# Layer-0 attention: near key blocks spread through each query tile, side work on other units, bias products regrouped

**Profile.** The page is one execution under the profiler, slowest core; times in us unless marked ns, Lnnn a source line. Parts: engine busy times, 40 slices in busy tenths (PEclk is TensorE's granted clock), DMA queues, the critical chain, the costliest instruction groups (busy, mean ns, idle before and its releaser), DMA issues. The chain is left out here.

```text
span 4630.8 us, 70923 instructions; the slowest of 8 cores (4540.3 to 4630.8 us)
## 1 busy us (share of the span) xinstructions
PE 3913.3 (85%) x22970; PEld 1734.6 (37%) x22970; DVE 2288.0 (49%) x3904; ACT 2173.9 (47%) x2464; POOL 634.7 (14%) x801
## 2 busy tenths in 40 slices
PE   3788699999988999179477866786999999999999
PEld 1334233333333333034232323332444444444444
DVE  3555355565655555166675537661333433333333
ACT  2556387877777778011354535453222222222222
POOL 1000111212111121000334313441000000000000
PEclk8899799999999999589786978698999999999999
DMA  9776644555645463646510222114101101111100
GB/s 206 237 234 229 213 155 157 170 185 163 191 143 172 157 182 108 175 139 223 150 60 25 57 83 78 29 48 140 71 33 35 44 33 35 44 33 35 44 23 32
DMA packets 289177, 529.13 MB, mean 114 GB/s; under 512 B 102168, under 2 KB 193304, under 8 KB 273560
## 3 DMA queue, kind: packets, MB, share of 16 engines
q1 hardware_dynamic: 257080, 397.71, 27.4%
q0 software_dynamic: 31744, 126.89, 9.7%
HBM read 359.96 MB, written 178.20 MB: 116 GB/s over the span
## 5 line engine op out<-in xcount | busy, mean ns | idle before, releaser
L874 ACT ACTIVATE b_ex<-b_sc 128x1024 bf16<-128x1024 f32 x1024 | 995.5, 1036 | 276.2 <-PE b_sc L782 129.8
L804 PE MATMUL b_oo<-b_ex,b_v 128*128 128x512 bf16 (+4 forms) x2528 | 662.1, 349 | 45.7 <-DVE b_ea L945 27.1
L1988 PE MATMUL g_pgu<-g_wg,g_xq 128*128 128x512 fp8e4 x2048 | 485.5, 380 | 20.7 <-DMA g_wu<-h_wu 16.7
L2089 DVE TENSOR_TENSOR g_gu<-g_pgu,g_sg 128x512 f32<-128x512 f32 x256 | 176.6, 690 | 642.4 <-PE g_pgu L1988 642.3
L1988 PE MATMUL g_pgu<-g_wu,g_xq 128*128 128x512 fp8e4 x2048 | 484.6, 379 | 0.7 <-DVE g_gu L2089 0.7
L2050 ACT ACTIVATE g_sg<-g_pgu,g_sga 128x512 f32<-128x512 f32 x256 | 175.8, 687 | 633.7 <-PE g_pgu L1988 633.7
L2016 PE MATMUL g_pd<-g_wd,g_hT 128*128 128x512 fp8e4 x2048 | 450.0, 381 | 1.1 <-DVE g_hT L2067 1.1
L763 PE MATMUL b_sc<-b_q,b_k 64*128 64x512 bf16 (+3 forms) x2432 | 413.0, 356 | 28.4 <-DVE b_t L891 27.1
L2016 PEld LDWEIGHTS g_pd<-g_wd,g_hT 128*128 128x128 bf16 x2048 | 201.0, 98 | 244.7 <-issue 4.8
L1988 PEld LDWEIGHTS g_pgu<-g_wu,g_xq 128*128 128x128 bf16 x2048 | 200.6, 98 | 243.5 <-issue 2.8
L1988 PEld LDWEIGHTS g_pgu<-g_wg,g_xq 128*128 128x128 bf16 x2048 | 195.4, 98 | 234.5 <-issue 23.3
(11 more groups left out here) (229 smaller groups left out, 5749.4 us busy)
## 6 DMA issues: line engine op xcount, KB each, us to landing
h_t<-b_rsb SPq DMA_DIRECT2D x32, 768.0 KB, 5.6
b_t<-h_t SPq DMA_DIRECT2D x32, 768.0 KB, 8.4
a_x<-x SPq DMA_DIRECT2D x32, 512.0 KB, 9.9
q_w<-wg POOLq DMA_DIRECT2D x16, 1024.0 KB, 8.3
h_qk<-a_qk SPq DMA_DIRECT2D x64, 256.0 KB, 5.1
h_v<-a_v SPq DMA_DIRECT2D x16, 1024.0 KB, 16.3
q_w<-wu POOLq DMA_DIRECT2D x16, 1024.0 KB, 7.1
q_w<-wd POOLq DMA_DIRECT2D x16, 1024.0 KB, 7.6
```

The costliest lines, as they stand in the source:

```text
L804: ins = pe.matmul(o_[:, a:b], tab[:, ci * 192 + 64 * h:ci * 192 + 64 * h + 128], ex[u % NA][:, h * 512 + a:h * 512 + b], start=(ci == 0), ...
L874: a.activation(ex[u % NA][:], sc[u % 2][:], AT.Exp, scale=0.125).then_inc(ex_ok, 1)
L1988: ins = pe.matmul(pgu[bank][:], xqT[G % 2][:, k * 512 + r * 128:k * 512 + (r + 1) * 128], w_[:, k * INNER + c * 512:k * INNER + (c + 1) * ...
L2089: v.tensor_tensor(gu[:, c * 512:(c + 1) * 512], pgu[(2 * n + 1) % 4][:], sg[n % 3][:], ALU.mult).then_inc(gu_ok, 1)
```

**Timings so far.**

| what | before |
|---|---|
| median of three runs | 4647.43 us |
| the profiled execution, time and span of its slowest core | 4632.32 us, 4630.8 us |
| the other cores' spans | 4540.3 to 4613.3 us |
| first to last start of the exponential (line 874) | 582.5 to 1853.1 us |
| in 582 to 1854 us: busy PE, DVE, ACT | 1181.04, 707.22, 995.78 us |
| granted clock of that stretch | 0.97 |
| one exponential of 128x1024, median, and how many | 1024 ns, x1024 |

**Reference program.**

```python
idx = clip(pos[None, :] - pos[:, None], -20, 20) + 20     # 2048 x 2048
attn1 = einsum('bhqd,bhkd->bhqk', q, k)                   # 16 heads of 64
attn2 = einsum('bhqd,qkd->bhqk', q, rel_k[idx])
attn = softmax((attn1 + attn2) / sqrt(64))
w1 = einsum('bhqk,bhkd->bhqd', attn, v)
w2 = einsum('bhqk,qkd->bhqd', attn, rel_v[idx])
x = x + ((w1 + w2) @ Wo.T) * silu(ffn(xn))
```

**Modification.** It alters the order of the key blocks in each tile, the units to which side work is tied, the order of transfers in the SP queue, and the order of the bias products in a near unit. The near blocks come at places 2, 4, 7, 9, 12, 14 of a tile (tiles with six) or 2, 5, 8, 11, 14 (with five). In a near unit the two 128-wide products come first, then the 32-wide ones. The accumulation starts with the first unit of a tile and not with block 0.

```diff
+def spread(qt):
+    near = [ci for ci in range(NT) if window(qt, ci) is not None]
+    rest = [ci for ci in range(NT) if window(qt, ci) is None]
+    slots = (2, 4, 7, 9, 12, 14) if len(near) == 6 else (2, 5, 8, 11, 14)
+    return [near.pop(0) if i in slots else rest.pop(0) for i in range(NT)]
...
-    UN = [(qt, ci) for qt in range(4) for ci in range(NT)]
+    UN = [(qt, ci) for qt in range(4) for ci in spread(qt)]
...
-    FLIP_AT, REL_AT, BAND_AT = (16, 18), (20, 22, 24, 26), (34, 36, 38, 40)
-    INV_AT, FAR_AT, FILL_AT, FAR_TAB_AT = 12, 28, 42, (41, 15, 50)
+    FLIP_AT, REL_AT, BAND_AT = (16, 19), (21, 22, 24, 26), (35, 37, 38, 40)
+    INV_AT, FAR_AT, FILL_AT, FAR_TAB_AT = 20, 28, 42, (43, 22, 51)
...
-        W_AT = {6: (0, 0), 7: (0, 1), 8: (0, 2), 10: (1, 0), 11: (1, 1), 13: (1, 2), 29: (2, 0), 30: (2, 1), 31: (2, 2)}
+        W_AT = {3: (0, 0), 4: (0, 1), 6: (0, 2), 9: (1, 0), 10: (1, 1), 12: (1, 2), 29: (2, 0), 31: (2, 1), 33: (2, 2)}
...
-                        if v in (9, 14, 33):
-                            keep(3 * P + (9, 14, 33).index(v))
+                        if v in (8, 14, 36):
+                            keep(3 * P + (8, 14, 36).index(v))
...
                         diag(P - 1)
-                        inverse(P - 1)
                     if P < NP:
                         strips(P, 0)
+                    if P >= 1:
+                        shift_out(P - 1)
+                        inverse(P - 1)
+                        shift_in(P - 1)
                     if P + 1 < NP:
                         far_v(P + 1, 1)
-                    if P >= 1:
-                        shift_out(P - 1)
-                    if P + 1 < NP:
                         skew_out(P + 1)
-                    if P >= 1:
-                        shift_in(P - 1)
-                    if P + 1 < NP:
                         skew_in(P + 1)
...
-                    for h in range(2):
-                        s_ = sc[u % 2][:, h * 512:(h + 1) * 512]
-                        tb = tt[i][h]
-                        for b in (ci, ci + 1, ci - 1):
+                    for bs in ((ci,), (ci + 1, ci - 1)):
+                        for h, b in [(h, b) for h in range(2) for b in bs]:
+                            s_ = sc[u % 2][:, h * 512:(h + 1) * 512]
+                            tb = tt[i][h]
...
-                        if ci == 0 and n >= 3:
+                        if v % 16 == 0 and n >= 3:
...
-                                ... start=(ci == 0), stop=False,
+                                ... start=(v % 16 == 0), stop=False,
```

More of the change, by code:

```diff
@@ L804, in values @@
                                 ins = pe.matmul(o_[:, a:b], tab[:, ci * 192 + 64 * h:ci * 192 + 64 * h + 128],
-                                                ex[u % NA][:, h * 512 + a:h * 512 + b], start=(ci == 0), stop=False,
+                                                ex[u % NA][:, h * 512 + a:h * 512 + b], start=(v % 16 == 0), stop=False,
                                                 skip_group_check=True)
```

**Forecast.** ACT's exponential was taken to bound far units and TensorE clustered near units, with some 267 us of ACT idle reachable. 85 + 15 + 45 - 35 = 110 us less gave 4537 us, between 4475 and 4610.

**Effect.** The kernel now needs 1.1% less time.

The changed kernel takes 4609.59 us (median of 17 runs) against 4647.43 us; the ratio is 0.9894, with a 95% interval of 0.9867 to 0.992. At 4647 us that is 49 us less, between 37 and 62: faster by 1.1%, so within 2%, and less than half of the 110 us that were forecast.

The account below looks back on a forecast made before the run.

Parts of the forecast that it names:

- What paces the phase: Attention phase: the exponential on ACT sets the pace among far units (0.95 us each), TensorE where near units follow one another.
- The spread: Near units of each tile: TensorE's surplus is worked off under surrounding far units' exponentials, removing half of ACT's idle, 85 us.
- The strongest way to the other side: Spread masks wait behind VectorE's 1.2 us weight operations, idling ACT 1.0 us in 10 near units per pair; about 4660 us.
- The bias order: Near units: issuing both heads' 128-wide products together saves some changes of shape on TensorE, 15 us.
- Inverse and transfers: Inverse at unit 20 and earlier shifted band: VectorE's wait for sums and most of TensorE's resulting waits go, 45 us.
- Losses at new places: Attention phase: a mask, a table operation or the transposes' load is met at new places, giving 35 us back.

**Why the prediction was right in direction and wrong in size.**

A pair of heads is 64 units, in tiles 0 to 3 of 16 key blocks each; near units are those at the diagonal band, which need more products on TensorE and, 19 of the 22, a mask from VectorE. The forecast was 110 us less, 4537 us; measured was a ratio of 0.9894 (0.9867 to 0.992), 49 us less. It gave "faster by over 2%" 0.58, and what came, within 2%, 0.37. **The main cause of the outcome is that the gain came from the moved inverse and the new order of transfers, together with the bias order, while the spread itself, forecast as the largest gain, cost time.** With near blocks back in ascending order and all else kept, the attention phase took 1205.9 us on the mean of the cores instead of 1235.4 us, and the kernel 4564.44 us, a ratio of 0.9868 (0.9801 to 0.9935) to the kernel before, whose interval overlaps with the changed kernel's; it is the phase that tells the two apart.

- **What paces the phase.** Said: ACT among far units, TensorE in clusters of near units. The paces hold: far units come every 0.90 to 0.92 us, and the first three full near units of tile 3 took 1.42 to 1.44 us each before. But the forecast took this for an amount of work that TensorE could do elsewhere, and that did not hold, as the next point says.
- **The spread, forecast 85 us less. This step failed.** It said that the extra work of TensorE in a near unit is worked off under the exponentials of the far units around it, and counted half of the idle time in front of near units as gained. Taken back alone, the spread proved to cost 29.5 us. Over tiles 0, 1 and 3 it changed 0.05 us of a pair: nothing was worked off. The forecast named the reason itself, two score buffers and the near unit's scores straight in front of its exponential, and still priced half as gained. Over two exponentials a full near unit of tile 3 took 2.13 to 2.43 us spread and 2.28 to 2.56 us clustered, hardly less; in a cluster two near units share that time, and spread it is a near one and a far one, which already runs at ACT's pace and wins nothing back. So three of the four took 1.43 to 1.53 us instead of 1.23 to 1.33 us, and that was made up elsewhere, most of all at the start of tile 0, where masks no longer stand behind output copies (2.54 to 0.96 us at one unit). In tile 2 the spread cost 1.77 us of each pair, 28 us, as it put masks between the combinations of the pair before: ascending order in tile 2 alone took the phase to 1208.0 us. TensorE's wait for masks, on the slowest core, was 17.5 us before, 34.0 us with everything but the spread and 63.9 us with it. The strongest way to the other side had named a wait for masks, behind weight operations and at 1.0 us in 10 units of a pair; the masks of tile 2 stood behind combinations instead, and with these masks and their products left out three units took 0.8, 1.1 and 1.5 us less. The Trainium skill's page "PSUM — Partial Sum Buffer", section "Engine vs sequencer instructions", states that VectorE's queue is strictly first in, first out and that matmuls start in program order; the trace agrees: a mask of 0.28 us waited behind a combination of 2.15 us, and TensorE 1.46 us for it, with the next unit's scores behind.
- **The bias order, forecast 15 us less.** Mis-sized on both sides. It saves 0.74 us in tile 0 and 1.02 us in tile 3 of each pair, 28 us over 16 pairs, but with it alone tile 1 grew by 2.35 us and the phase stayed at 1251.7 us (1251.5 before): there TensorE and VectorE met loads that were not there yet (3.48 and 7.72 us of waiting in one pair). Part of that is coming earlier; the load of the sums was slower too in that execution (6.7 us against 3.9 us on core 6), and the two were not told apart. Once those waits were moved too, its saving was free to show: the 1.02 us in tile 3 stand in the changed kernel's run without the spread as well. No run took the bias order out of the changed kernel, so its share there stays open. Where the bias products change less often between 128 and 32 columns, a clustered near unit fell from 1.42 to 1.22 us. The Trainium skill's page "TensorEngine Tiling (Array Packing)", section "Key Properties", states that a change of tiling mode drains TensorE; this is in accord with it, though no run measured the drain by itself.
- **Inverse and transfers, forecast 45 us less.** Too small, if the bias order's share is counted here. With side work and transfers moved as in the change, and no spread on either side, the phase went from 1251.7 to 1205.9 us, 46 us. The bias order is in both, so this holds whatever of its saving came free by the moved waits. It is also what was left after the loss of the next point; without it, it would have been some 70 us. The cause was half seen. The two belong together: the late inverse alone took 4.1 us off tile 1 and added 8.1 us to tile 2, because its store then held up the shifted band in the queue (16 waits of up to 16.0 us); the transfer order alone took 29 us off the phase.
- **Losses at new places, forecast 35 us.** The masks in tile 2 are such a loss (28 us, above). A second came with the moved side work: against the run with the new transfer order alone tile 2 is 1.47 us longer, 24 us over 16 pairs. Its band products stand at units 35, 37, 38, 40 and no longer at every second unit; each waits for a combination of 2.15 us, and two units last 1.8 us. TensorE's wait for the combinations rose from 28.3 to 41.2 us, which speaks for it, but other work was moved in the same run, and no run moved the band products alone.

So the terms were 85 + 15 + 45 - 35 against, in the phase and on the mean of the cores, -30 for the spread, 0 for the bias order alone and 46 for the rest on top of it, the second loss included: 16 us. That the total still came out faster is owed to a gain larger than its term making up for the one with the wrong sign. The slowest core counts, and the longest phase fell by 32 us (1273.9 to 1242.1). The slowest core of each profiled execution accounts for the 23 us between the two: its phase fell by 30.1 us (1270.6 to 1240.5), and it began 2.9 us later and took 4.5 us more behind it. The rest of the 49 us is in part scatter, as the profiled execution of the changed kernel is the slowest of the nine that count (4584.0 to 4609.6 us); what else makes it up stays open.

**What to carry to other kernels.**

Spreading heavy units among light ones gained nothing here, as the engine that paces the light ones was saturated (0.90 to 0.92 us a unit) and two buffers let the heavy work start no earlier. Before such a change, compare the time over two steps, not one, and ask what other engine's work will now stand between. Whether a third score buffer would change this no run shows. Before moving a wait of one in-order queue, look at what stands behind it in every other one: the late inverse was a gain in VectorE's queue and a loss of 8 us per pair in the queue of transfers. A saving ahead of a transfer that is waited for was worth nothing until the wait was moved (the bias order: 28 us saved, 0 seen), so judge a change by where the next wait stands, and run it both alone and together with the others.

**What was not expected of the hardware.**

Where no transfer is waited for, the same units take the same time on all cores: in the changed kernel tile 0 took 17.23 us on each of the 8 cores, while tile 1, with its wait for a load, ranged from 18.66 to 20.13 us. In the run with the late inverse the stages behind the attention, which it does not change, took 2804.0 us on the mean against 2769.9 us before, at a granted clock of 0.892 to 0.900 against 0.916 to 0.923 for the whole execution; what lowered it no run tells.
